# Chunk 0's routed experts from sorted token pairs in 15 tiles, chunk 1 dense, with four of the 15 weight copies of a layer on ScalarE

**Trace summary.** The page is one execution under the profiler, slowest core; times in us unless marked ns, Lnnn a source line. Parts: engine busy times, 40 slices in busy tenths (PEclk is TensorE's granted clock), DMA queues, the critical chain, the costliest instruction groups (busy, mean ns, idle before and its releaser), DMA issues.

```text
span 1356.1 us, 25471 instructions; the slowest of 8 cores (1352.6 to 1356.1 us)
## 1 busy us (share of the span) xinstructions
PE 1246.4 (92%) x8190; PEld 992.0 (73%) x8190; DVE 952.0 (70%) x2350; ACT 984.7 (73%) x2461; POOL 131.1 (10%) x147
## 2 busy tenths in 40 slices
PE   7898899999999979999999999889999999988897
PEld 4767676777778867767777787667777778876776
DVE  6687888777544788897675367898876644556844
ACT  4655788878765779888787567888878874756864
POOL 2343000000002220000000022100000001220002
PEclk9786889999999999999999999999999999998998
DMA  4002211101001231110010013221101001121100
GB/s 129 2 1 72 63 42 46 30 13 34 9 19 55 71 90 42 42 46 23 19 29 8 27 56 93 63 54 44 27 21 24 24 13 42 49 78 35 46 15 28
DMA packets 35650, 55.08 MB, mean 41 GB/s; under 512 B 7616, under 2 KB 16832, under 8 KB 35008
## 3 DMA queue, kind: packets, MB, share of 16 engines
q1 hardware_dynamic: 35520, 53.44, 14.6%
HBM read 32.05 MB, written 0.13 MB: 24 GB/s over the span
## 4 chain that ended last, share of the span: by engine, by line
PE 60%; DVE 16%; issue 15%; ACT 7%; POOL 1%; DMA 1%; SPq 0%; ACTq 0%; DVEq 0%; POOLq 0%
PE ps_o L2139 13%; PE ps_t L2114 11%; PE ps_s L2095 7%; PE ps_s L2096 6%; PE ps_t L2177 4%; PE ps_s L1978 3%; PE ps_s L1980 3%; PE ps_s L1979 3%; ACT arena L1190 3%; DVE ps_s L1666 2%; PE ps_o L2058 2%; DVE arena L1327 2%; DVE qs L1653 2%; DVE arena L712 1%; DVE arena L1638 1%
## 5 line engine op out<-in xcount | busy, mean ns | idle before, releaser
L1666 DVE CUSTOM_DVE_ANT_0 ps_s<-ps_s,masks 128x1024 f32<-128x1024 f32 (+7 forms) x416 | 320.7, 782 | 96.1 <-PE ps_s L2096 94.9
L1167 ACT ACTIVATE arena<-ps_t 128x512 f32<-128x512 f32 (+3 forms) x624 | 294.5, 516 | 107.8 <-PE ps_t L2114 107.1
L1190 ACT ACTIVATE arena<-ps_s,negmax 128x1024 f32<-128x1024 f32 (+7 forms) x416 | 321.9, 774 | 38.5 <-DVE negmax L1666 35.1
L2114 PE MATMUL ps_t<-ident,arena 128*128 128x128 f32 x1920 | 283.6, 276 | 10.0 <-ACT arena L1218 3.5
L2095 PE MATMUL ps_s<-k_hi,qs 128*128 128x512 f32 (+2 forms) x624 | 244.4, 395 | 21.5 <-ACT arena L1190 19.7
L2114 PEld LDWEIGHTS ps_t<-ident,arena 128*128 128x128 f32 x1920 | 223.2, 141 | 53.3 <-issue 31.9
L2139 PE MATMUL ps_o<-arena 128*64 128x256 f32 x1920 | 232.4, 387 | 5.0 <-issue 4.5
L2096 PE MATMUL ps_s<-k_lo,qs 128*128 128x512 f32 (+2 forms) x624 | 215.4, 355 | 0.0
L2139 PEld LDWEIGHTS ps_o<-arena 128*64 128x64 f32 x1920 | 132.0, 137 | 77.8 <-issue 22.8
L2095 PEld LDWEIGHTS ps_s<-k_hi,qs 128*128 128x128 f32 x624 | 120.0, 192 | 67.6 <-issue 49.5
L1703 DVE TENSOR_TENSOR arena<-arena,ps_s 128x512 f32<-128x512 f32 (+1 forms) x112 | 72.4, 647 | 94.7 <-ACT arena L1204 90.5
(11 more groups left out here) (261 smaller groups left out, 1787.5 us busy)
## 6 DMA issues: line engine op xcount, KB each, us to landing
arena<-arena SPq DMA_DIRECT2D x316, 64.0 KB, 2.0
arena<-w_gate_up SPq DMA_DIRECT2D x56, 256.0 KB, 2.7
wqkv<-w_attn SPq DMA_DIRECT2D x28, 192.0 KB, 2.4
arena<-w_down SPq DMA_DIRECT2D x4, 1024.0 KB, 6.3
wo<-w_o SPq DMA_DIRECT2D x28, 128.0 KB, 2.1
wlay<-w_layer SPq DMA_DIRECT2D x4, 133.0 KB, 5.0
hT<-u_feat SPq DMA_DIRECT2D x2, 256.0 KB, 4.0
x<-u_tok SPq DMA_DIRECT2D x1, 512.0 KB, 6.4
```

The costliest lines, as they stand in the source:

```text
L1167: act.activation(prob_t[:, quad, p, hh, k0:k1, :], ps_t[:, ch % 2, 0:(k1 - k0) * P].rearrange("p (k n) -> p k n", n=P), ACT.Copy).then_inc ...
L1190: act.activation(prob[:, n % R_PROB, 0:w], scores_of(n, 0, w), ACT.Exp, scale=-1.0, bias=negmax[:, n % R_ROW:n % R_ROW + 1], accum_out=row ...
L1666: dve.tensor_tensor_reduce(out=scores_of(n, 0, w), in0=scores_of(n, 0, w), in1=mask, scale=1.0, scalar=3e38, op0=ALU.add, op1=ALU.min, acc ...
L2114: ins = pe.transpose(ps_t[:, ch % 2, k % CT * P:(k % CT + 1) * P], prob[:, n % R_PROB, k * P:(k + 1) * P], ident[:, :])
```

**Starting point.**

| what | value |
|---|---|
| time, median of 3 runs | 1363.53 us (1363.49 to 1364.26) |
| the profiled execution, and its span on the slowest core | 1357.87 us, 1356.1 us |
| PE busy | 1246.4 us (92%), 8190 matmuls |
| ScalarE busy | 984.7 us (73%) |
| VectorE busy | 952.0 us (70%) |
| GpSimd busy | 131.1 us (10%) |
| chain that ended last | PE 60%, VectorE 16%, issue 15%, ScalarE 7% |
| gate and up products (L1978 to L1980), 226 times each | 93.1, 87.3, 87.5 us of PE busy time |
| down products (L2177), 832 | 102.2 us of PE busy time |
| a 64 KB transfer from SBUF to SBUF, issue to landing | 2.0 us |

**Task.**

```python
def _moe(x, wr, wg, wu, wd):
    logits = x @ wr
    probs = softmax(logits, axis=-1)
    topv, topi = top_k(probs, K)                      # K = 2 of E = 8
    topv = topv / sum(topv, axis=-1, keepdims=True)
    comb = sum(one_hot(topi, E) * topv[..., None], axis=-2)
    out = zeros_like(x)
    for e in range(E):
        h = silu(x @ wg[e]) * (x @ wu[e])
        out = out + comb[..., e:e + 1] * (h @ wd[e])
    return out
for l in range(L):                                    # L = 4
    x = clip(x + attention(rms(x, ln1_w[l]), ...), -100, 100)
    x = clip(x + _moe(rms(x, ln2_w[l]), ...), -100, 100)
```

**Change tried.** In layers 0 to 2 chunk 0's experts are no longer computed for all tokens. After the router, VectorE and PE rank the 1,024 (token, expert) pairs of chunk 0 by expert; each expert's pairs are padded to whole tiles of 128 rows, 15 tiles at most. GpSimd writes each token's row to its two places in DRAM with indirect DMA, the rows come back in order, and PE transposes them. A tile then takes one expert's gate and up weights (four unsplit float32 products of 128x128) and two down products. Which expert is known only at run time, so the weights are addressed by a register: the down weights in place, the gate and up weights after a copy of 128x512 to a fixed buffer, 11 copies of a layer by GpSimd and 4 by ScalarE. The results go to DRAM, eight indirect DMAs gather them by token, and VectorE adds them to the stream with the two router weights. A layer's weights of all eight experts now stay resident, and its expert slots are 15 tiles and 16 half experts instead of 32 half experts. Chunk 1, and all of layer 3, stay dense. The sort, the rows' way and the norms of the next layer have new slots.

```diff
+LAG_BACK = 3
+TILES_MAX = 2 * CT + NE - 1
+ROWS_MAX = (TILES_MAX + 1) * P
+W_ALL = 2 * FF + 2 * DM
+STAGE_OF = [0, 1, 2, 3, 4, 5, 0, 1, 2, 3, 4, 5, 2, 3, 4]
+ACT_STAGES = [7, 9, 11, 13]
...
-    ("qk_split", 0): -65, ("qk_split", 1): -40, ("norm", 0, 0): -14, ("tr", 0, 0): -12,
-    ("qk", 0, 0, 0): (-11, 2, 3, 4), ("qk", 0, 2, 0): (-9, 2, 3, 4),
-    ("qk", 1, 0, 0): (-8, 2, 5, 6), ("qk", 0, 1, 0): (-6, 2, 3, 4), ("qk_split", 2): -5,
-    ("qk", 1, 1, 0): (-4, 2, 4, 5), ("qk", 1, 2, 0): (-2, 2, 3, 4), ("v", 0): 0, ("qk_split", 3): 1,
...
+    ("qk_split", 0): -65, ("qk_split", 1): -40, ("combine", 0): -11, ("combine", 1): -10, ("norm", 0, 0): -10, ("tr", 0, 0): -8,
+    ("qk", 0, 0, 0): (-6, 2, 3, 4), ("qk", 0, 1, 0): (-5, 2, 3, 4), ("qk", 0, 2, 0): (-3, 2, 3, 4),
+    ("qk_split", 2): -1, ("qk", 1, 0, 0): (0, 1, 4, 5), ("v", 0): 1, ("v", 1): 2, ("qk_split", 3): 6,
+    ("qk", 1, 1, 0): (3, 1, 4, 5), ("qk", 1, 2, 0): (5, 1, 4, 5),
...
-    ("qk", 3, 1, 1): (99, 1, 4, 5), ("wo", 1, 1): 103, ("gu_split", 0): 108, ("wo", 2, 1): 122,
...
+    ("qk", 3, 1, 1): (99, 1, 4, 5), ("wo", 1, 1): 103, ("gu_split", 0): 140, ("wo", 2, 1): 122,
+    ("gu_split", 1): 144, ("ht", 0): 107, ("ht", 1): 110, ("ht", 2): 113,
+    ("ht", 3): 133, ("wo", 3, 1): 134, ("norm", 1, 1): 135, ("tr", 1, 1): 137, ("rt", 1): 139,
...
+            for i in range(TILES_MAX):
+                put(("tile", l, i))
+        for e in range(NE):
             for fh in range(2):
-                put(("gu", l, c, e, fh))
-                if fh == 0 and 1 <= n < len(experts) - 1:
-                    slots[-1]["gu_split"] = l * NCH * NE + n + 1
+                put(("gu", l, 0 if l == LAST else NCH - 1, e, fh))
+                if fh == 0 and 1 <= e < NE - 1:
+                    slots[-1]["gu_split"] = l * NE + e + 1
...
+        w_all = cut(NE * W_ALL)
+        w_of = w_all.rearrange("p (e n) -> p e n", n=W_ALL)
+        idle = prob_t[:, 0].rearrange("p a b c d -> p (a b c d)")
+        tile_gate = idle[:, 0:512].rearrange("p (a b) -> p a b", a=2)
+        tile_a = idle[:, 512:1280].rearrange("p (a b) -> p a b", a=3)
+        tile_y = idle[:, 1280:1792].rearrange("p (a b) -> p a b", a=4)
+        back = idle[:, 1792:2816].rearrange("p (a b) -> p a b", b=DM)
+        stages = [half[:, n, :] for n in range(2) for half in unsplit] + [
+            idle[:, 2816 + n * 2 * FF:2816 + (n + 1) * 2 * FF] for n in range(2)]
+        def together(i):
+            return (moved[0], moved[1], hT, moved[0])[i][:, 0:CW]
...
+            def load_group(ev):
+                _, l, i = ev
+                n = len(group_tiles(i))
+                if i == 0:
+                    sp.wait_ge(s_scatter, 16 * 2 * CT * (l + 1))
+                    sp.wait_ge(s_tiles_at, l + 1)
+                else:
+                    sp.wait_ge(s_side, SIDE["ht", l, i - 1] + 1)
+                sp.dma_start(gathered[:, 0:n * DM].rearrange("p (t d) -> p t d", d=DM),
+                             sent[i * CT * P:(i * CT + n) * P, :].rearrange("(t p) d -> p t d", p=P))\
+                    .then_inc(s_load, 16)
+            def store_tile(i):
+                t = TILES[i][2]
+                sp.wait_ge(s_ev, CHUNK["back", i] + 1)
+                sp.dma_start(made[t * P:(t + 1) * P, :], tile_y[:, i % 4, :]).then_inc(s_store[i % 4], 16)
...
+            def scatter(l):
+                if l == 0:
+                    pool.wait_ge(s_zeros, 16 * (TILES_MAX + 1) // CT)
+                pool.wait_ge(s_rows_of, l + 1)
+                pool.wait_ge(s_load, 16 * CT * l)
+                for t in range(CT):
+                    for choice in range(2):
+                        pool.indirect_dma_start(
+                            sent, bass.IndirectOffsetOnAxis(ap=row_of[:, choice * CT + t:choice * CT + t + 1], axis=0),
+                            hn[:, t, :], None).then_inc(s_scatter, 16)
+            stage_regs = [pool.alloc_register(f"staged{i}") for i in range(TILES_MAX)]
+            def stage_weights(i):
+                _, l, t = TILES[i]
+                if t == 0:
+                    pool.wait_ge(s_tiles_at, l + 1)
+                    pool.load(stage_regs, expert_at[0:1, 0:TILES_MAX])
+                    for e in range(NE):
+                        weights_here(pool, l * NE + e)
+                    if l:
+                        pool.wait_ge(s_gu, first_gu(l))
+                before = staged_before(i)
+                if before is not None:
+                    pool.wait_ge(s_tg, before + 1)
+                elif STAGE_OF[t] >= CT:
+                    pool.wait_ge(s_pv, first_unit(l + 1) // 4 - 1)
+                at = nc.s_assert_within(pool.snap(stage_regs[t]), 0, (NE - 1) * W_ALL)
+                pool.tensor_copy(stages[STAGE_OF[t]], w_all[:, bass.ds(at, 2 * FF)]).then_inc(s_wt, 1)
+            def gather(l):
+                for q in range(4):
+                    pool.wait_ge(s_store[q], 16 * len([i for i in range(first_tile_of(l + 1)) if i % 4 == q]))
+                for choice in range(2):
+                    for t in range(CT):
+                        n = choice * CT + t
+                        pool.indirect_dma_start(
+                            back[:, n, :], None, made, bass.IndirectOffsetOnAxis(ap=row_of[:, n:n + 1], axis=0))\
+                            .then_inc(s_gather[choice], 16)
             for k in range(NS):
+                if rank_at(k - 1):
+                    l = rank_at(k - 1)[1]
+                    scatter(l)
+                    for t in range(CT):
+                        stage_weights(first_tile_of(l) + t)
+                t = main_at(k, "tile")
+                if t and t[2] + CT < TILES_MAX:
+                    if not staged_by(TILE[t] + CT)[0]:
+                        stage_weights(TILE[t] + CT)
+                if gather_at(k) is not None:
+                    gather(gather_at(k))
...
+            def tile_tanh(i):
+                l = TILES[i][1]
+                act.wait_ge(s_tg, i + 1)
+                if i - first_tile_of(l) >= 2:
+                    act.wait_ge(s_ta, i - 1)
+                else:
+                    act.wait_ge(s_pv, first_unit(l + 1) // 4 - 1)
+                act.activation(tile_gate[:, i % 2, :], bank(TILE_BANKS[i][0])[:, 0:FF], ACT.Tanh, scale=0.5)\
+                    .then_inc(s_th, 1)
+            act_regs = [act.alloc_register(f"copied{i}") for i in range(TILES_MAX)]
+            def copy_weights(i):
+                _, l, t = TILES[i]
+                if t == ACT_STAGES[0]:
+                    act.wait_ge(s_tiles_at, l + 1)
+                    act.load(act_regs, expert_at[0:1, 0:TILES_MAX])
+                    for e in range(NE):
+                        weights_here(act, l * NE + e)
+                act.wait_ge(s_tg, staged_before(i) + 1)
+                at = nc.s_assert_within(act.snap(act_regs[t]), 0, (NE - 1) * W_ALL)
+                act.activation(stages[STAGE_OF[t]], w_all[:, bass.ds(at, 2 * FF)], ACT.Copy).then_inc(s_wa, 1)
+            def back_out(i):
+                act.wait_ge(s_t, CHUNK["back", i] + 1)
+                if i >= 4:
+                    act.wait_ge(s_store[i % 4], 16 * (i // 4))
+                act.activation(tile_y[:, i % 4, :], ps_t[:, CHUNK["back", i] % 2, 0:DM], ACT.Copy, scale=0.5)\
+                    .then_inc(s_ev, 1)
...
+            def rank(ev):
+                l, chunk = ev[1], slice(0, CT)
+                dve.wait_ge(s_side, SIDE[ev] + 1)
+                dve.tensor_copy(ranks, side_bank[:, 0:(CT + 1) * NE].rearrange("p (t e) -> p t e", e=NE))\
+                    .then_inc(s_sf, 1)
+                dve.wait_ge(s_sf, SIDE[ev] + 1)
+                step(dve.tensor_tensor(over, ranks[:, CT, :].unsqueeze(2).to_broadcast([P, NE, CT]),
+                                       full[:, :].unsqueeze(1).to_broadcast([P, NE, CT]), ALU.is_gt))
+                step(dve.tensor_reduce(tiles_of_e[:, :], over, AX.X, ALU.add))
+                step(dve.tensor_tensor(below, tiles_of_e[:, :].unsqueeze(1).to_broadcast([P, NE, NE]), less[:, :, :],
+                                       ALU.mult))
+                step(dve.tensor_reduce(first_tile[:, :], below, AX.X, ALU.add))
+                dve.tensor_tensor(begun, tile_no[:, :].unsqueeze(2).to_broadcast([P, TILES_MAX + 1, NE]),
+                                  first_tile[:, :].unsqueeze(1).to_broadcast([P, TILES_MAX + 1, NE]), ALU.is_ge)
+                step(dve.scalar_tensor_tensor(out=places, in0=first_tile[:, :].unsqueeze(1).to_broadcast([P, CT, NE]),
+                                              scalar=float(P), in1=ranks[:, 0:CT, :], op0=ALU.mult, op1=ALU.add))
+                dve.tensor_reduce(begun_sum, begun, AX.X, ALU.add)
+                dve.tensor_tensor(picked[:, 0:CT, :], comb[:, chunk, :], places, ALU.mult)
+                step(dve.tensor_tensor(picked[:, CT:2 * CT, :], pr[:, chunk, :], places, ALU.mult))
+                step(dve.tensor_reduce(slot_of[:, :], picked, AX.X, ALU.add))
```

(143 more changed lines are left out.)

205 lines of the change are left out of this document (156 added, 49 removed), and 7 rows, old and new, of tables (POSITIONS, POSITIONS_LAST).

**Predicted.** The prediction took TensorE to bound the replaced stage; 17 us saved a layer, less about 2 for sorting and rows and 2 for cover, gives net 13, 39 in all: 1363.5 - 39 is about 1324 us, range 1296 to 1350.

**Outcome.** Slower: a run takes 1.1% more time than it did.

The changed kernel is slower: 1375.61 us (median of 10 runs, 1369.18 to 1380.97) against 1361.08 us before (10 runs on the same chips, 1356.40 to 1365.53). The ratio, 1.0114 with a 95% interval of 1.0083 to 1.0145, is that of the runs in which no die was held at a lower granted clock, and one further run of the changed kernel, 1450.23 us with cores 0 to 3 at a clock of 0.80, is not in the median. The forecast was 1324 us. (The ten times of the kernel before lie 0.7% apart, so the 0.1% given with its first three runs was too narrow.)

The account below looks back on a forecast made before the run.

Parts of the forecast that it names:

- TensorE bounds the replaced stage: Layer 0, chunk 0's experts: TensorE busy in all 44 us from 398 to 442 us, at full clock.
- the tiles save 17 us a layer: Chunk 0's experts, three layers: tiles at 20 us a layer replace eight experts at 37 us, saving 17 us.
- The price of a tile: TensorE in chunk 0's tiles: six products of 0.11 us, 0.66 us a tile; 15 tiles 10 us, transposing rows adds 2.
- the handoffs: Chunk 0's tiles: product, tanh, two VectorE operations and weight copy set the pace, 1.3 us a tile, 20 us a layer.
- The weight copies: One per tile, priced from nearest rows: 1.29 us for GpSimd's addition, 0.60 us for ScalarE's pass of the same shape.
- about 4 us a layer are given back: Per layer: about 2 us for sorting and the rows' way, an estimated 2 us for less cover; net saving 13 us.
- The way to the other side: Gathers arrive late, VectorE waits, chunk 1's experts stop: 15 us a layer more, 1369 us; slower by over 0.2%: chance 0.08.

**Why the prediction was wrong.**

The forecast was 1324 us, a saving of 39 us; measured was a loss of 14.5 us (1375.6 against 1361.1). The main cause is one that the forecast did not hold at all: **on cores 4 to 7 GpSimd's indirect transfers stop the other engines.** With the 16 indirect transfers of a layer replaced by plain ones of the same size the kernel took 1342.8 us, 1.0% less than before (ratio 0.9902, 0.9886 to 0.9919), and in the profiled run all cores ended within 5 us of each other. With them it took 1371.5 us on the same chip (one run, with the two batch entries exchanged between the cores, with cores 4 to 7 behind the others as before that exchange). The other part is that most of the 16 us saved in layers 1 and 2 were given back at their seams, where one stage hands over to the next: even without indirect transfers the kernel saved 13 us and not 39. On that chip the change cost 15 us where 39 were to be saved; of these 54 us the indirect transfers are 29, the shortfall of the rest is the other 25 to 26. Point by point:

1. **That TensorE bounds the replaced stage, and that the tiles save 17 us a layer: the bound right, the size near, by luck (point 2).** The stage of chunk 0's experts went from 47.1 to 30.7 us, 16.4 us saved, in every layer and on every core.

2. **The price of a tile (15 tiles, each one expert over 128 rows, replace eight dense experts): wrong, hidden by the margin.** The forecast gave a tile six products of 0.11 us, 0.66 us, read from 16 matmul instructions in 1.78 us. Those were 8 float32 products of two instructions each. A tile takes 12 instructions, 1.34 us on the chain, so TensorE and not the handoffs sets the tiles' pace: it is busy 28.8 of 30.8 us. Fifteen tiles are 20 us of these, and about 10 us of the stage are other work, before as after (47.1 less 37 for eight experts). The forecast's 1.3 us a tile, meant for handoffs, was by luck TensorE's own price. The Trainium skill ("FP8 and Floating Point Precision", TensorE Precision Notes) says that true float32 makes four passes through the array. The trace agrees: a float32 product of 128 columns takes 0.22 us, and a float32r pass of 512 columns 0.23 to 0.24 us, so a column takes 3.8 times as long.

3. **The weight copies: harmless, and half the price of the row taken for them.** The forecast's nearest rows were 1.29 us on GpSimd and 0.60 on ScalarE; they take 0.61 us on GpSimd and 0.63 on ScalarE. With all 15 on GpSimd the stage stayed at 30.6 us, and the kernel took 1371.75 us, beside 1371.49 for the changed kernel with the batch entries exchanged.

4. **That about 4 us a layer are given back (2 for the sort and the rows' way, 2 for thinner cover): the term that was mis-sized.** Without any indirect transfer 8 us came back in layer 0 (core 5, where the clock was full before that stage in both kernels), and on core 7 15.8 us in layer 1: attention 269.8 us instead of 263.3, the way to the first expert 6.0 instead of 3.9, chunk 1's experts 46.2 instead of 40.7, and the way to the next unit 4.8 instead of 3.0. The layer took 357.4 us, the kernel before 358.0.

The late sum, with the norm and queries that wait for it, is some 5 to 6 us of it. Chunk 0's result must be gathered before the next layer's first norm, so that norm and the first queries stand later in the order of work, and three of the query products now stand between attention's units. Layer 0 has no such sum ahead of it, and its attention lost 2 us where those of layers 1 and 2 lost 6 to 7 (core 5). With the sum left out and the norm and queries where they stood before, attention of layer 1 took 264.5 us, and the layer 349.3.

The rest lies in and around chunk 1's experts, and that run did not remove it in layer 1 (46.0 us). One part is the router of chunk 1. In the changed kernel, behind the last tiles, on core 7 in layer 0 (start us, us, what; top and topi are the router, the last two the last tile's product):

```profile
439.50 0.39 DVE top L2053 x4
440.02 0.66 DVE topi L2056 x5
...
442.41 0.43 DVE arena L2117
442.87 0.43 DVE arena L2121
```

The router stands in VectorE's order ahead of the last tile's product, and TensorE's last down products wait for that. Before, dense experts kept TensorE busy for 6.1 of 7 us at this place. With plain transfers it was busy 5.0 of the 9.2 us behind the tiles, and its clock fell from 2.4 to 1.2 GHz for 3.4 us. On core 0 of the changed kernel the dense products during such a fall took 0.43 us instead of 0.23.

The larger part of what chunk 1's experts lost is the clock. Their 46.2 us with plain transfers went at a mean granted clock of 0.85, the 40.7 us of the kernel before at 1.00. On core 3 of the changed kernel, where the clock was 1.00 too, they took 42.7 us. So about 3.5 of the 5.5 us go with the clock, and 2.0 us are lost at full clock. Why the clock was lower with plain transfers stays open: it fell to 0.5 for 3.4 us, and it also stood at 0.81 for stretches of 15 us.

5. **The way to the other side: the number near, the cause another.** The forecast's slower case, 1369 us, had VectorE stand behind eight late gathers. On core 0, layer 0, the first four gathers had landed at 444.9 us and their sum began at 450.5, the last four at 451.0 and theirs at 452.1, so VectorE did not wait for them; nor did it on cores 5 and 7. What made the kernel slower is that rises of semaphores which have nothing to do with the transfers came late while these ran. On core 5 an attention score product ended at 667.8 us, and VectorE, free and waiting for it alone, began at 674.7. This was while the sorted rows were written, which the forecast had hidden behind attention. With plain writes and indirect gathers the kernel took 1350.1 and 1352.9 us on another chip (the kernel before 1356.8 there), so the writes cost more than the gathers.

6. **The measure.** The forecast summed one core's path. The loss is on four cores of eight. In the profiled run cores 0 to 3 took 1340 us, 13 us less than before, and the slowest of cores 4 to 7 took 1375. It is not their data: with the two batch entries exchanged cores 4 to 7 still ended last (1349 to 1370 us, cores 0 to 3 1338 to 1342).

Why the indirect form does this on cores 4 to 7, and not on 0 to 3, no run here shows. A run with the same indirect transfers at ordered rows was not made, so a part of the row order in it is not ruled out, though exchanging the data left it unchanged. Nor does a run show whether the recording of the trace, which loses completions on these same cores, has a part in the delay.

**What to carry to other kernels.**

Ask of a shorter stage what it covered: here 16 us saved in the middle were 16 us less cover for a router, a norm and the next layer's first queries, and a result that must be gathered from DRAM arrives on the chain that starts the next layer. Read the granted clock of a stage before its growth is put down to the schedule. Look at all cores before believing one: a mechanism that works on four cores can stop the other four, and the slowest core is the time. Count instructions, not products, when a price is read from a float32 row.

**What the runs showed of the hardware.**

- While indirect transfers of GpSimd (128 rows of 512 B, 1.0 us each to issue) run on cores 4 to 7, rises of semaphores of TensorE come up to 7 us late; VectorE and ScalarE stand waiting for them. 75 to 92 of the 384 completions of the writes are recorded there, and 382 to 384 on cores 0 to 3. With plain transfers of the same size from the same queue neither is seen. The Trainium skill ("DMA: Bandwidth & Descriptors", Why a DMA increments its semaphore by 16 and not by 1) states that for GpSimd's queue all 16 engines post one increment each, whatever the shape. The trace agrees on cores 0 to 3, with 16 for each transfer.
- VectorE's additions of the gathered rows take 0.34 us each alone, and 1.38 us beside an addition of GpSimd. Core 0, layer 0, four additions and then the next four, of which the second meets GpSimd's:

```profile
450.49 1.13 DVE L2132 SCALAR_TENSOR_TENSOR x<-arena,wtop,x 128x128 f32<-128x128 f32 x4
...
452.13 2.17 DVE L2132 SCALAR_TENSOR_TENSOR x<-arena,wtop,x 128x128 f32<-128x128 f32 x4
452.23 1.39 POOL L1145 TENSOR_TENSOR x<-x,arena 128x512 f32<-128x512 f32 x1 [2.23 <-ACT arena L1475]
```

  The first four take 1.13 us, the next four 2.17. The Trainium skill ("SBUF — State Buffer", Who interferes with whom) states that a VectorE instruction with two SBUF inputs contends with a GpSimd instruction that reads SBUF, and that the port pair they share is an exclusive lock. The trace agrees, with 1.38 us in place of 0.34 beside GpSimd's 1.39.
